# Value products of attention in runs of two key tiles, with eight probability buffers

## What was changed

The value products of steps 0 and 1, and of steps 2 and 3, of a group of heads now stand together in the schedule, at the slot where the second of the two stood. In slots of a sample, the four steps of the first group stood at 8, 12, 14 and 15 and now stand at 12, 12, 15 and 15; the others follow 11 slots later for each group, so that step 12 (the first of the last group) moves from slot 41 to slot 1 of the next sample. There are eight probability buffers instead of four, and buffer k has the width of key tile k mod 4 (512, 384, 256 or 128 columns) instead of 512: 40 KB a partition in all instead of 32 KB. ScalarE's wait for a free buffer and all indices go by `PBUF`.

```diff
-PBUF = 4
+PBUF = 2 * TILES
 ...
-PV_LAG = 5
+PV_LAG, PV_STEPS = 5, 2
+PV_AT = {s: LAST_UNIT[s - s % PV_STEPS + PV_STEPS - 1] + PV_LAG for s in range(STEPS)}
 ...
-        out += [("last pv", s) for s, u in last_unit.items() if u + PV_LAG == slot + NEXP]
-        out += [("pv", s) for s, u in last_unit.items() if u + PV_LAG == slot]
+        out += [("last pv", s) for s, at in PV_AT.items() if at == slot + NEXP]
+        out += [("pv", s) for s, at in PV_AT.items() if at == slot]
 ...
-            out += [("last pv", g * TILES + kt) for u, (g, kt, h, n) in enumerate(EXP_UNITS) if h + n == 4 and u + PV_LAG >= NEXP]
+            out += [("last pv", s) for s, at in PV_AT.items() if at >= NEXP]
 ...
-        pb = [sb(f"pb{k}", [P, 4, SEQ]) for k in range(PBUF)]
+        pb = [sb(f"pb{k}", [P, 4, SEQ - k % TILES * P]) for k in range(PBUF)]
```

More of the change, by code:

```diff
@@ L930, in schedule @@
     out, done = [], 0
-    last_unit = LAST_UNIT
     for slot in range(NEXP):
```

## The computation

```python
q, k, v = (to_heads(q), to_heads(k), to_heads(v))
scores = jnp.einsum('bhqd,bhkd->bhqk', q, k) / jnp.sqrt(jnp.float32(hd))
causal = jnp.tril(jnp.ones((s, s), bool))
scores = jnp.where(causal, scores, jnp.finfo(scores.dtype).min)
attn = jax.nn.softmax(scores, axis=-1)
o = jnp.einsum('bhqk,bhkd->bhqd', attn, v)
o = o.transpose(0, 2, 1, 3).reshape(b, s, d) @ w_o
```

## Where the time went without the edit

| what | value |
|---|---|
| time, median of 3 runs | 951.76 us (932.46 to 953.36) |
| profiled execution: its time, its span | 934.41 us, 932.7 us |
| TensorE matmuls busy | 732.1 us (78%) |
| VectorE busy | 642.8 us (69%) |
| ScalarE busy | 483.1 us (52%) |
| GpSimd busy | 415.5 us (45%) |
| value products L2052, 1024 matmuls | 98.5 us busy, 0.5 us idle before them |
| exponentials L1538, 352 instructions | 192.0 us busy |
| row maxima L1675, 352 instructions | 209.7 us busy |
| mean granted TensorE clock | 0.92 of full speed |

### Its profile

One profiled execution on the slowest core, in us unless ns is written; L12 is line 12 of the kernel. 1 busy time (PEld: TensorE's weight loads), 2 busy tenths in 40 slices (PEclk: granted clock), 3 DMA queues, 4 the chain that ended last, 5 costly groups with the idle time before them and its releaser, 6 DMA issues. The chain is left out here.

```text
span 932.7 us, 18408 instructions
## 1 busy us (share of the span) xinstructions
PE 732.1 (78%) x5462; PEld 491.8 (53%) x5462; DVE 642.8 (69%) x1580; ACT 483.1 (52%) x999; POOL 415.5 (45%) x526
## 2 busy tenths in 40 slices
PE   5887788887446669998989798989778898999600
PEld 2565655655324435454544454444337897999500
DVE  4788899898535657686969586969533576557753
ACT  3555555655132335656556555566654464566524
POOL 1344233443221222236354535353514668767863
PEclk9999999999677969999999989999989999999955
DMA  1000111000056641225252523220152223325341
GB/s 46 18 29 18 40 40 40 23 29 18 29 169 195 226 144 52 78 73 154 74 156 72 123 64 102 73 82 24 38 161 60 72 59 82 89 63 159 113 115 46
DMA packets 80719, 75.76 MB, mean 81 GB/s; under 512 B 15687, under 2 KB 65203, under 8 KB 80622
## 3 DMA queue, kind: packets, MB, share of 16 engines
q1 hardware_dynamic: 74934, 62.45, 23.6%
q0 software_dynamic: 4608, 8.60, 2.7%
q10 hardware_dynamic: 1080, 3.54, 1.1%
HBM read 44.49 MB, written 25.25 MB: 75 GB/s over the span
## 5 line engine op out<-in xcount | busy, mean ns | idle before, releaser
L1538 ACT ACTIVATE pb<-psB 128x512 f32<-128x512 f32 (+1 forms) x352 | 192.0, 559 | 158.0 <-PE psB L2033 133.9
L1675 DVE TENSOR_REDUCE mx<-psB 128x1 f32<-128x384 f32 (+3 forms) x352 | 209.7, 635 | 78.8 <-PE psB L2013 77.9
L2011 PE MATMUL psB<-kx,qx 72*128 72x384 bf16 (+3 forms) x512 | 135.6, 312 | 15.3 <-DMA kx<-k_parts 10.4
L2033 PE MATMUL psB<-qx,kx 75*128 75x256 bf16 (+3 forms) x512 | 130.1, 310 | 19.6 <-DMA qx<-mparts 14.5
L1495 POOL TENSOR_SCALAR_AFFINE_SELECT pb<-pb 128x512 f32<-128x512 f32 x112 | 71.0, 639 | 135.0 <-ACT pb L1538 134.2
L2013 PE MATMUL psB<-hide,ident 128*128 128x128 bf16 x512 | 103.0, 226 | 0.0
L2052 PE MATMUL psB<-pb,vx 128*32 128x512 f32 (+3 forms) x1024 | 98.5, 459 | 0.5 <-POOL pb L1495 0.5
L2158 PE MATMUL psB<-hT_e,w1t 128*128 128x128 f32 x624 | 85.0, 280 | 15.1 <-issue 7.7
L1464 POOL DMA_INDIRECT results<-y_e,hin x78 | 78.5, 1006 | 39.1 <-ACT y_e L1577 19.3
L2033 PEld LDWEIGHTS psB<-qx,kx 75*128 75x128 bf16 x512 | 45.8, 100 | 91.0 <-ACT pb L1538 53.1
L291 POOL TENSOR_TENSOR ra<-upto,a 128x512 f32<-128x512 f32 x32 | 32.9, 1038 | 122.3 <-DVE a L541 107.8
(11 more groups left out here) (238 smaller groups left out, 1348.4 us busy)
## 6 DMA issues: line engine op xcount, KB each, us to landing
qx<-q_parts SPq DMA_DIRECT2D x84, 96.0 KB
kx<-k_parts SPq DMA_DIRECT2D x72, 96.0 KB
hin<-slots SPq DMA_DIRECT2D x78, 65.0 KB, 1.9
ys<-results SPq DMA_DIRECT2D x16, 256.0 KB, 3.4
q_parts<-qpart SPq DMA_DIRECT2D x8, 384.0 KB, 3.7
k_parts<-kpart SPq DMA_DIRECT2D x8, 384.0 KB, 4.1
kx<-k_parts ACTq DMA_DIRECT2D x24, 96.0 KB
xin<-in_L_attn_X SPq DMA_DIRECT2D x8, 256.0 KB
```

The source lines that it names most:

```text
L1538: nc.scalar.activation(pb[step % PBUF][:, h0:h0 + heads, 0:width], src, ACT.Exp).then_inc(exp_ready, 2 if u == NEXP - 1 else 1)
L1675: nc.vector.tensor_reduce(mx[:, h0:h0 + heads, qt], ps[:, S_BANK + u % banks, 0:heads * width].rearrange("p (h n) -> p h n", n=width), AX. ...
L2011: nc.tensor.matmul(out, qx[q][0:QK_ROWS, h0 + j, qt * P:(qt + 1) * P], kx[q][0:QK_ROWS, h0 + j, 0:width], start=True, stop=False)
L2033: ins = nc.tensor.matmul(out, kx[q][0:MAX_ROWS, 4 * g + h0 + j, kt * P:(kt + 1) * P], qx[q][0:MAX_ROWS, 4 * g + h0 + j, kt * P:SEQ], start ...
```

## Forecast, written ahead of the run

The prediction took TensorE as the fullest engine in the attention (45.8 of 50 us busy). From 951.8 us it took 13 us off for joints and added 7 us at sample ends: about 946 us, range 926 to 955.

## Measured

New time over old: 1.0235, so slower.

The kernel after took 957.94 us (median; 952.85 to 966.31), the kernel before 941.94 us (928.91 to 953.36) in the same comparison; the ratio between them is 1.0235, with a 95% interval of 1.0178 to 1.0292. The change made the kernel slower, by 2.35% or about 22 us of these 936.8. In the two profiled executions (934.41 and 958.71 us) the spans are 932.7 and 957.0 us, and the mean granted TensorE clock went from 0.92 to 0.895.

What follows compares the result with a forecast made beforehand.

Steps and rivals of the forecast that it cites:

- The saved joints: TensorE's value products: 128 steps go from 126 runs to 63, 0.21 us saved each, 13 us less.
- That this saving shortens the stage: Attention: TensorE, the fullest engine at 45.8 of 50 us, so its savings should mostly shorten the stage.
- only wait four slots longer: First steps of groups except the last: only wait four slots; last steps keep their slots, so nothing behind is delayed.
- The sample's end: Last group's first step moves behind the row-maxima wait, which grows about 1.07 us at seven boundaries: 7 us back.
- slower case of 971 us: Long runs starve VectorE and ScalarE, 25 us, and TensorE leaves the longer wait at low clock; slower by over 2%: 0.08.
- Starved VectorE and ScalarE: Runs of 512 and 384 columns starve both engines, losing about 0.79 us once in each of 32 groups, 25 us.
- The buffers: Wider buffers alone should give nothing, since ScalarE's waits on freed buffers do not stand out.

## Review

### Why the prediction was wrong

The prediction said 946 us for a kernel before of 951.8 us, that is, 0.6% faster, with 955 us as the upper end. Measured, the change made the kernel 2.35% slower (interval 1.78 to 2.92%), with a median of 957.94 us. The 951.8 us were the median of three times that lie 21 us apart; in ten executions the kernel before had a median of 941.94 us, so the distance to the forecast is larger than 957.94 and 946 make it look.

**The main cause.** A 512-column value product that TensorE did in dead time just ahead of a wait was moved behind that wait, in the second and in the last group of heads. The wait in the last group is for the row maxima of the next sample, which come back through a transfer; the one in the second group is for a division on VectorE. TensorE then stands still there, and behind the pause its granted clock falls to half: from 380 to 660 us its mean went from 0.98 to 0.94. With only these two steps and their partners put back to their old slots, and six of eight runs of two steps kept, the clock was 0.98 again and the kernel took 1.0023 (0.9984 to 1.0062) of the time before. Putting back the steps of the last group alone left 1.0167, and moving only the last group's first step in the old schedule cost 1.0165: the sample's end alone, or the other groups without it, is enough for most of the loss.

**The saved joints: right in size.** The prediction took 0.21 us for each joint of two steps that is no longer left and entered again, 63 of them, 13 us. The runs show 1.71 and 0.86 us where the steps alone took 1.92 and 1.07 us, again 0.21 us each. Over the whole kernel the busy time of the value products fell from 98.5 to 94.2 us only, as the runs at half clock hide part of the gain; with useless matmuls added ahead of two waits, so that the clock was nearly always full, it was 85.1 us, 13.4 less than before. The Trainium skill, "TensorEngine Tiling (Array Packing)", section Key Properties, has a mechanism for it: a change of the array's tiling mode drains TensorE. The trace agrees in that a joint costs 0.21 us; it does not show the drain itself.

**That this saving shortens the stage: wrong.** The prediction reasoned that TensorE, busy 45.8 of 50 us, was the limit, so what it saves shortens the stage mostly. With the two harmful moves taken back, and six joints saved in a sample (6 x 0.21 = 1.3 us), the shortest samples went from 44.4-44.5 to 43.85-43.90 us, 0.6 us, and the time of the whole kernel did not move measurably. TensorE waits 0.5 us more in each sample for VectorE's division ahead of turning the attention output, since the first group's first step no longer stands there, and in 280 us it waits 8.7 us for exponentials where it had been 4.6; its wait for the row maxima is shorter, 3.8 us instead of 9.2. That these waits are where the rest of the saving went is likely, but was not tested.

**That the other first steps "only wait four slots longer" and nothing behind the groups is delayed: wrong.** This step of the prediction failed. The prediction looked for what depends on a moved step and found nothing. It did not look for what stands behind the step's old place. In the kernel before, the first step of the second group ran 1.06 us while VectorE finished row maxima and came to its division of the first group's output; the turning of `h` (the normalised output of the attention layer for the sample before) behind it then found the division done or nearly so. In the kernel after, TensorE waits 1.03 us for it at that place, 6.2 us in six samples; with the two smaller places, the turning of the attention output (3.0 us) and the counting of ranks (1.4 us), these waits are 10.6 us that the kernel before did not show among its waits of TensorE's matmuls there.

**The sample's end: seen, but priced at half.** This is the other step that failed. The prediction took one lost time of 1.07 us at each of seven ends, 7 us. Moved alone in the old schedule, this step cost 1.65% (1.04 to 2.26%), about 15 us. The wait for the row maxima grew by less than forecast, from 9.2 to 11.6 us in six samples, and the moved step came on top of it; what the sum left out is the half clock. The prediction named the low clock only as a condition of its slower case of 971 us, and the 25 us that it added there were for starved engines alone, so the clock stood at nothing in both sums. In the kernel after, the run of 512 and 384 columns behind that wait took 3.00 us at a granted clock of 0.50 and 1.71 us elsewhere at full clock. A mean clock of 0.94 instead of 0.98 is, as there are two levels, 280 x 2 x 0.04, about 22 us more at half clock; an estimate of its price is half of that, 11 us, as the run of two steps takes nearly twice as long there. When useless matmuls filled TensorE's time ahead of the wait for the row maxima and ahead of the turning of `h`, the clock was 0.99 and six samples took 277.6 us in the trace, against 289.0 without them and 274.0 before: 11.4 of 15.0 us came back although only work had been added. The measured times agree in direction (1.0144, interval 1.0048 to 1.0240, against 1.0235) but are too scattered to give that share by themselves.

The Trainium skill, "TensorE: Matmul & The Clock Gate", section "HAM oscillation — how this bites in real kernels", describes a matmul loop whose every block starts at half clock because a wait for data precedes it. The trace agrees in kind, with shorter waits than that loop has: behind a pause of 1.95 us at a sample's end the granted clock fell to 0.50. It also shows that the pause alone does not decide. In the kernel before, two ends of samples had nearly the same pause, and the 384-column step behind it ran at full clock at one and at half clock at the other:

```profile
429.06 0.39 PE L2033 MATMUL psB<-qx,kx 75*128 75x512 bf16 x1 [1.49 <-DMA qx<-mparts]
...
430.40 0.85 PE L2052 MATMUL psB<-pb,vx 128*32 128x384 f32 x8
...
568.10 0.39 PE L2033 MATMUL psB<-qx,kx 75*128 75x512 bf16 x1 [1.47 <-DMA qx<-mparts]
...
569.69 1.51 PE L2052 MATMUL psB<-pb,vx 128*32 128x384 f32 x8
```

**Starved VectorE and ScalarE, the other half of that slower case: not what happened.** With six of eight runs of two steps kept the loss was gone. The row maxima on VectorE waited 101.2 us for TensorE in the kernel after and 77.9 before, but 75.7 us with the two harmful moves taken back: these longer waits came with TensorE's pauses and half clock, not with the runs.

**The buffers: right.** Eight buffers of the tiles' widths alone gave 1.0028 (0.9984 to 1.0071).

What stays open is how the loss divides exactly between the pauses themselves and the clock behind them: the kernel with both waits filled gives 11.4 of 15.0 us for the clock in one trace. The first steps of the first and the third group, whose new waits are 3.0 us in six samples and 1.4 us in five, were not tried by themselves.

### What to carry to other kernels

Before a piece of work on a busy in-order engine is moved, look at what stands right behind its old place: if it is a wait, the piece may be filling it for nothing, and behind the wait it costs its time. On TensorE look also at the granted clock in windows behind the longest waits, before and after, since the matmuls behind such a pause may run at half clock, which by one trace was the larger part of the loss here. In this kernel a saving of 0.21 us a joint was not worth a moved filler, and without the two harmful moves it still did not show in the time.

### What the runs showed of the hardware

- A pause of about 1 us on TensorE was followed by half clock: with only the last group's steps put back, TensorE waited 1.05 us for VectorE ahead of the turning of `h` and worked 1.21 of 2 us in the window around it, and the granted clock of the windows from 457.45 us was 0.50.
- Filling one pause can shift the fall of the clock to another place: with only the wait for the row maxima filled, the mean clock from 380 to 660 us rose from 0.94 to 0.96 only; with the pause ahead of the turning of `h` filled too it was 0.99.
- Adding 46 useless matmuls of 128 columns a sample shortened the traced attention of the kernel after by 11.4 us in six samples.
